# Moving the source-degree norm of a graph layer from the stored node rows into the edge loop

### What is the reference?

```python
def _L0_gnn_ref(h, edge_index, edge_type, relation_emb, ...):
    h_src, r_uv = h_hc[src], r_hc[edge_type]
    m = clifford_linear(h_src * r_uv, msg_w, msg_b)
    gate = sigmoid(r_uv.reshape(E, -1) @ gate_w.T + gate_b)
    m = m * gate
    deg_src = segment_sum(ones, src)                 # counted from the lists
    deg_dst = segment_sum(ones, dst)
    norm = maximum(deg_src[src] * deg_dst[dst], 1.0) ** (-0.5)
    m = m * norm
    h_agg = segment_sum(m, dst)
    return clifford_linear(h_hc + h_agg, upd_w, upd_b)

h = maximum(layernorm(x), 0.0)
x = x + _L0_gnn_ref(h, ...)
```

### What does the change do?

The lots are stored as they come out of the layer norm, with a column of ones at 256. The norm goes to DRAM by itself, as a 258th column, in two transfers whose runs are one 4-byte element each. In the edge loop each chunk's product is multiplied by the gathered norm, which makes three `scalar_tensor_tensor` of one `tensor_tensor`. The steps of the gate chain are issued one by one after the pairs from the 30th on, and the node rows in SBUF are cleared lot by lot.

```diff
 Sizes
+        self.DR = D + 2
 prepare, SyncE
-                def store_lot(n):
-                    lot = DVE_LOTS[n]
-                    sp.wait_ge(dve_rows, n + 1)
-                    sp.dma_start(dram["h_tab"][lot * LOT * P:(lot + 1) * LOT * P, :].rearrange("(t p) d -> p t d", p=P),
+                def store_lot(lot):
+                    sp.wait_ge(h_ready, lot_done(lot))
+                    sp.dma_start(dram["h_tab"][lot * LOT * P:(lot + 1) * LOT * P, 0:z.DX].rearrange("(t p) d -> p t d", p=P),
                                  acc[:, lot * LOT:(lot + 1) * LOT, 0:z.DX]).then_inc(hs_out[batch_of[lot]], 16)
                 for pair in range(PAIRS):
-                    if pair >= MIXED:
-                        sp.wait_ge(norm_col, 1)
-                        while lots < 2 + pair - MIXED:
-                            store_lot(lots)
-                            lots += 1
                     store_pair(pair)
                     if pair + 2 < PAIRS:
                         load_row(pair + 2)
+                    if lots < LOTS and lot_done(lots) <= pair + 2:
+                        store_lot(lots)
+                        lots += 1
...
+                sp.wait_ge(norm_out, 32)
 prepare, ScalarE
-                def scale(n):
-                    lot = ACT_LOTS[n]
...
-                    for k in range(lot * LOT, lot * LOT + LOT):
-                        last = nc.scalar.activation(acc[:, k, 0:D], acc[:, k, 0:D], ACT.Copy, scale=src_norm[:, k:k + 1])
...
+                def store_norm(n):
+                    act.wait_ge(norm_ready, 1)
+                    half = z.NT // 2
+                    act.dma_start(dram["h_tab"][n * half * P:(n + 1) * half * P, z.DX:z.DR].rearrange("(t p) d -> p t d", p=P),
+                                  src_norm[:, n * half:(n + 1) * half].rearrange("p (t d) -> p t d", d=1),
+                                  allow_slow_non_contiguous=True).then_inc(norm_out, 16)
+
+                def gates(n):
+                    if n < z.KT:
...
+                        nc.scalar.activation(junk[n % 2], prod[:, n, 0:D], ACT.Copy, accum_out=logit[:, n:n + 1]).then_inc(logit_ready, 1)
...
                 for pair in range(PAIRS):
...
+                    if GATES <= pair:
+                        gates(pair - GATES)
+                    if MIXED < pair <= MIXED + 2:
+                        store_norm(pair - MIXED - 1)
 prepare, GpSimd
+                nc.gpsimd.memset(acc[:, 0:z.NT, D:D + 1], 1.0).then_inc(ones_col, 1)
...
                 for pair in range(20, PAIRS):
                     add_x(pair)
-                    if pair == PAIRS - 3:
-                        clear(0)
-                clear(1)
-                clear(2)
+                    if pair >= MIXED:
+                        clear(pair - MIXED)
+                for lot in range(PAIRS - MIXED, LOTS - 3):
+                    clear(lot)
 prepare, VectorE
-                nc.vector.tensor_copy(acc[:, 0:z.NT, D], src_norm[:, :]).then_inc(norm_col, 1)
-                for lot in DVE_LOTS:
-                    dve.wait_ge(h_turned, lot_done(lot))
-                    for k in range(lot * LOT, lot * LOT + LOT):
-                        last = nc.vector.tensor_scalar(acc[:, k, 0:D], acc[:, k, 0:D], src_norm[:, k:k + 1], None, ALU.mult)
-                    last.then_inc(dve_rows, 1)
 stage_4
-        hrow = sb("hrow", [P, 2, BODY, z.DX], F32)
+        hrow = sb("hrow", [P, 2, BODY, z.DR], F32)
 stage_4, VectorE
-                        product = ps_rel[q % 2][:, :, 0:z.DX]
-                        nc.vector.tensor_tensor(product, product, hrow[:, odd, places(q), :], ALU.mult).then_inc(msg_ready[q], 1)
+                        for k in range(TRI):
+                            product, rows = ps_rel[q % 2][:, k, 0:z.DX], hrow[:, odd, TRI * q + k, :]
+                            last = nc.vector.scalar_tensor_tensor(out=product, in0=product, scalar=rows[:, z.DX:z.DR],
+                                                                  in1=rows[:, 0:z.DX], op0=ALU.mult, op1=ALU.mult)
+                        last.then_inc(msg_ready[q], 1)
 gnn_layer
-        "h_tab": nc.dram_tensor("h_tab", [z.NP, z.DX], F32).ap(),
+        "h_tab": nc.dram_tensor("h_tab", [z.NP, z.DR], F32).ap(),
```

More of the change, by code:

```diff
@@ L112, in prepare @@
         MIXED = -(-(z.NT - ALONE) * 3 // 5)
-        ACT_LOTS = [5, 7, 10, 12]
-        DVE_LOTS = [lot for lot in range(LOTS) if lot not in ACT_LOTS]
+        GATES = 29
         acc = t["acc"]
@@ L236, in prepare @@
         row_out = [sem(f"row_stored{n}") for n in range(2)]
-        norm_col = sem("norm_col_ready")
-        dve_rows = sem("hs_dve_rows")
-        act_rows = sem("hs_act_rows")
+        ones_col = sem("ones_column_set")
+        norm_out = sem("norm_column_stored")
         batches = [(0, 5), (5, 9), (9, LOTS - 3), (LOTS - 3, LOTS)]
@@ L324, in _ @@
                 lots = 0
+                sp.wait_ge(ones_col, 1)
                 for pair in range(PAIRS):
-                    if pair >= MIXED:
-                        sp.wait_ge(norm_col, 1)
-                        while lots < 2 + pair - MIXED:
-                            store_lot(lots)
-                            lots += 1
                     store_pair(pair)
@@ L333, in _ @@
                         load_row(pair + 2)
-                for n in range(lots, len(DVE_LOTS)):
-                    store_lot(n)
+                    if lots < LOTS and lot_done(lots) <= pair + 2:
+                        store_lot(lots)
+                        lots += 1
                 sp.wait_ge(row_out[0], 16 * (PAIRS // 2 + 1))
@@ L429, in row @@
                     nc.scalar.copy(flat(base_row[:, s, :, :]), ps_out[s][:, :]).then_inc(row_ready, 1)
-                def scale(n):
-                    lot = ACT_LOTS[n]
+                def store_norm(n):
                     act.wait_ge(norm_ready, 1)
-                    act.wait_ge(h_turned, lot_done(lot))
-                    for k in range(lot * LOT, lot * LOT + LOT):
-                        last = nc.scalar.activation(acc[:, k, 0:D], acc[:, k, 0:D], ACT.Copy, scale=src_norm[:, k:k + 1])
[L437 to L441, removed]
+                    half = z.NT // 2
+                    act.dma_start(dram["h_tab"][n * half * P:(n + 1) * half * P, z.DX:z.DR].rearrange("(t p) d -> p t d", p=P),
+                                  src_norm[:, n * half:(n + 1) * half].rearrange("p (t d) -> p t d", d=1),
+                                  allow_slow_non_contiguous=True).then_inc(norm_out, 16)
@@ new lines, in gates @@
+                def gates(n):
+                    if n < z.KT:
+                        if n == 0:
+                            act.wait_ge(prod_ready, 1)
+                        at_least(act, logit_ready, n - 1)
+                        nc.scalar.activation(junk[n % 2], prod[:, n, 0:D], ACT.Copy, accum_out=logit[:, n:n + 1]).then_inc(logit_ready, 1)
+                    elif n == z.KT:
+                        act.wait_ge(logit_ready, z.KT)
+                        nc.scalar.activation(gate[:, :], logit[:, :], ACT.Sigmoid, bias=gate_b[:, :]).then_inc(gate_ready, 1)
+                        act.wait_ge(gate_ready, 1)
+                    elif n <= 2 * z.KT:
+                        k = n - z.KT - 1
+                        nc.scalar.activation(gated[:, k, 0:D], rel[:, k, :], ACT.Copy, scale=gate[:, k:k + 1]).then_inc(gated_ready, 1)
+                    elif n == 2 * z.KT + 1:
+                        nc.scalar.copy(gated[:, :, D], gate[:, :]).then_inc(gated_ready, 1)
+                        act.wait_ge(gated_ready, z.KT + 2)
+                        nc.scalar.copy(t["table"][:, :, 0, :], gated[:, :, :]).then_inc(table_ready, 1)
+                    elif n == 2 * z.KT + 2:
+                        act.dma_start(dram["rg_tab"][0:(z.KT - 1) * P, :].rearrange("(k p) d -> p k d", p=P),
+                                      gated[:, 0:z.KT - 1, 0:z.DR]).then_inc(stored, 16)
+                        act.dma_start(dram["rg_tab"][(z.KT - 1) * P:z.R, :],
+                                      gated[0:z.RL, z.KT - 1, 0:z.DR]).then_inc(stored, 16)
+                    elif n == 2 * z.KT + 3:
+                        nc.scalar.activation(logit[:, 0:1], t["eps"][:, :], ACT.Sqrt)
@@ L448, in _ @@
                 turned_back(0)
-                left, lots = EARLY * PART, 0
+                left = EARLY * PART
                 for pair in range(PAIRS):
@@ L558, in add_x, with clear @@
                     nc.gpsimd.tensor_tensor(base_row[:, s, :, :], base_row[:, s, :, :], x_row[:, s, :, :], ALU.add).then_inc(x_added, 1)
[L560 to L563, removed]
+                def clear(lot):
+                    lot0, lot1 = batches[batch_of[lot]]
+                    pool.wait_ge(hs_out[batch_of[lot]], 16 * (lot1 - lot0))
+                    pool.wait_ge(h_turned, lot_done(lot))
+                    nc.gpsimd.memset(flat(acc[:, lot * LOT:(lot + 1) * LOT, :]), 0.0).then_inc(cleared, 1)
                 for n in range(EARLY + 2):
```

(26 more changed lines are left out.)

### Where does the old version spend its time?

One profiled execution on the slowest core, in us unless ns is written; L12 is line 12 of the kernel. 1 busy time (PEld: TensorE's weight loads), 2 busy tenths in 40 slices (PEclk: granted clock), 3 DMA queues, 4 the chain that ended last, 5 costly groups with the idle time before them and its releaser, 6 DMA issues. The chain is left out here.

```text
span 2346.7 us, 55502 instructions
## 1 busy us (share of the span) xinstructions
PE 2241.1 (96%) x18731; PEld 2190.0 (93%) x18731; DVE 2023.2 (86%) x2734; ACT 1880.0 (80%) x2577; POOL 1646.6 (70%) x1711
## 2 busy tenths in 40 slices
PE   5899389999999999999999999999999999999999
PEld 4789289999999999999999999999999999999987
DVE  8898678888888888888888888888888888888877
ACT  6875478888888888888888888888888888888875
POOL 7733577777777777777777777777777777777731
PEclk9899689999999999999999999999999999999999
DMA  9244944554555555555555555555555555555536
GB/s 311 90 148 146 288 129 132 132 132 132 132 130 138 141 137 139 141 141 138 141 140 138 140 141 140 139 141 137 139 140 137 137 140 137 136 139 139 135 84 208
DMA packets 262813, 340.68 MB, mean 145 GB/s; under 512 B 35381, under 2 KB 210835, under 8 KB 262767
## 3 DMA queue, kind: packets, MB, share of 16 engines
q0 software_dynamic: 76768, 212.01, 34.3%
q1 hardware_dynamic: 180415, 122.83, 17.9%
q10 hardware_dynamic: 5584, 5.24, 0.8%
HBM read 299.66 MB, written 40.29 MB: 145 GB/s over the span
## 5 line engine op out<-in xcount | busy, mean ns | idle before, releaser
L956 POOL DMA_INDIRECT hrow<-h_tab,idx x1563 | 1478.5, 946 | 491.5 <-issue 463.0
L1105 PE MATMUL ps_rel<-table,one 128*128 128x258 f32 x12504 | 1610.2, 285 | 27.5 <-ACT one L1023 23.2
L1105 PEld LDWEIGHTS ps_rel<-table,one 128*128 128x128 f32 x12504 | 1544.8, 190 | 33.1 <-issue 30.7
L1015 ACT ACTIVATE one<-typ_b,rel_id 128x768 fp32r<-128x768 f16 x783 | 675.6, 929 | 2.9 <-DMA typ_b<-typ_row 2.9
L1219 DVE TENSOR_TENSOR ps_rel<-ps_rel,hrow 128x771 f32<-128x771 f32 x521 | 503.6, 967 | 191.4 <-PE ps_rel L1105 168.7
L1008 ACT CAST high<-ps_rel 128x771 fp32r<-128x771 f32 x521 | 419.5, 805 | 307.1 <-DVE ps_rel L1219 306.9
L1023 ACT ACTIVATE one<-one 128x2304 fp32r<-128x2304 f32 x261 | 557.3, 2135 | 0.0
L1225 DVE TENSOR_TENSOR low<-ps_rel,high 128x771 fp32r<-128x771 f32 x521 | 500.1, 960 | 40.5 <-ACT high L1008 23.6
L1124 PE MATMUL ps_sum<-high,member 128*128 128x258 f32 x1563 | 396.7, 282 | 2.4 <-DVE acc L1239 2.4
L1124 PE MATMUL ps_sum<-low,member 128*128 128x258 f32 x1563 | 395.9, 282 | 0.0
L1124 PEld LDWEIGHTS ps_sum<-high,member 128*128 128x128 f32 x1563 | 296.4, 190 | 2.6 <-issue 2.6
(11 more groups left out here) (140 smaller groups left out, 987.9 us busy)
## 6 DMA issues: line engine op xcount, KB each, us to landing
typ_b<-typ_row SPq DMA_DIRECT2D x261, 192.0 KB
hrow<-h_tab,idx POOLq DMA_INDIRECT x1563
base_out<-work SPq DMA_DIRECT2D x49, 256.0 KB, 2.1
work<-in_x SPq DMA_DIRECT2D x48, 256.0 KB, 2.9
acc<-in_x SPq DMA_DIRECT2D x6, 1792.0 KB, 15.3
h_tab<-acc SPq DMA_DIRECT2D x10, 899.5 KB, 10.5
acc<-base_out SPq DMA_DIRECT2D x50, 128.0 KB
out<-acc SPq DMA_DIRECT2D x50, 128.0 KB
```

Of the source, the lines that this page charges most:

```text
L956: nc.gpsimd.indirect_dma_start(rows, None, dram[table], bass.IndirectOffsetOnAxis(ap=index, axis=0)).then_inc(landed, 16)
L1015: last = nc.scalar.activation(one[:, g, k, :].rearrange("p (r n) -> p r n", r=TRI), typ_b[:, g, :, 0:2 * P], ACT.Abs, bias=t["rel_id"][:, ...
L1105: mm = nc.tensor.matmul(ps_rel[q % 2][:, m, 0:z.DM], one[:, g, k, col:col + P], t["table"][:, k, a, :], start=(k == 0 and a == 0), stop=(k ...
```

### How long did it take before?

| what | value |
|---|---|
| median of 3 runs | 2350.2 us (2348.58 to 2351.11) |
| profiled execution, time / span | 2348.42 / 2346.7 us |
| busy: PE, DVE, ACT, POOL | 2241.1, 2023.2, 1880.0, 1646.6 us |
| `prepare`: last VectorE instruction (`flag`) starts | 282.88 us |
| edge loop: VectorE's first instruction / first `relate` | 294.16 / 303.20 us |
| in 1000 to 2200 us: PE, DVE, ACT busy | 1195.61, 1052.65, 1002.06 us |
| in 260 to 300 us: PE busy | 4.70 us |
| q1 queue: packets, share of 16 engines' span | 180415, 17.9% |

### Faster or slower?

The kernel now needs 2.0% more time.

| | before | after |
|---|---|---|
| median | 2349.39 us (2347.46 to 2351.11, 4 runs) | 2395.9 us (2393.77 to 2396.99, 4 runs) |
| profiled span | 2346.7 us | 2395.3 us |
| ratio, 95% interval | | 1.0201 [1.0188, 1.0214] |
| edge loop starts (ScalarE's first index cast) | 294.95 us | 275.98 us |
| first `relate` to the start of the last run of `relate` matmuls | 303.20 to 2275.89: 1972.7 us | 284.22 to 2323.21: 2039.0 us |

The kernel became slower by 46.5 us. In the profiled executions the edge loop starts 19.0 us sooner and takes 66.3 us longer.

The account below looks back on a forecast made before the run. The prediction took the kernel to be bound by its edge loop, with TensorE nearly always busy. It summed 2350 + 65 (loop) - 12 (preparation) = 2403 us and predicted 2400 us, between 2362 and 2440.

Parts of the forecast that it names:

- The mechanism that it named for the loop: Edge loop: the longer multiply lengthens the chain returning to TensorE, which has at most 0.12 us to spare.
- The length of three instructions: Edge loop multiply: one new instruction 0.481 us, two 0.88, three 1.28 us, against 0.96 today; link grows 0.32 us.
- The way for the time to end on the other side: Edge loop: three instructions without 0.12 us start-up each, multiply near 1 us, total 2333 us; faster by over 0.2%: 0.17.
- The loop's term: Edge loop: 0.32 us less spare time leaves some 0.25 us in each of 260 pairs, 65 us slower.
- the step that failed: Edge loop: the second triple of a pair has room for its own 0.32 us, so nothing was charged.
- The preparation: Stage before the edge loop: would end near 282 us, where it took until 294; 12 us gained.
- The estimate for the stage without the small transfers: Preparation: 18.66 us of VectorE scaling and ScalarE's share leave, stores move; stage ends about 25 us sooner.
- 50 to 60 ns: End of preparation: time per 4-byte packet of the norm; 12,544 elements take 40 to 50 us from about 237 us.
- the 13 of the prediction: Preparation: cost of the norm's 4-byte transfers, between the 25 us gain without them and the 12 us forecast.

### Why the prediction came close

The prediction was 2400 us, and 2395.9 us were measured: slower, as forecast, with a net of 46.5 us where 53 (2403 before rounding) had been summed. The mechanism that it named for the loop was the right one. That the sum came so near is in part luck: it charged too much to the first triple of each pair and nothing to the second, and it had the preparation end by another path than it did.

**The main cause.** The edge loop was made longer by 66 us (1972.7 to 2039.0 us) because VectorE's multiply grew from 0.96 to 1.28 us, and that multiply is a link of a chain with almost no time to spare: relate, multiply, split, one-hots, next relate. With the old multiply put back everywhere and all else of the change kept, the loop took 1972.0 us. With ScalarE's one-hot instruction cut from 2.13 to 1.50 us and the long multiply kept, it took 1962.7 us, with VectorE busy for 95% of the time in 1000 to 2200 us and TensorE for all of it. So the loss is latency in that chain, and not the amount of VectorE's work.

**The length of three instructions: right.** It was summed from one of 0.481 us and two of 0.88 us as 1.28 us, and three take 1.27 to 1.28 us. The way for the time to end on the other side, that they would follow each other without start-up, did not happen: each adds 0.40 us, where a third of the single instruction's 0.96 us is 0.32 us.

The Trainium skill says in "VectorE: DVE Perf Modes", section "The TRN2 errata — SBUF-src ops pay a fixed extra latency per instruction", of VectorE and ScalarE instructions that read SBUF: a latency is exposed between instructions, so that a single large tile pays it once and many small tiles pay it each time; it advises tiles of 512 elements and more. The multiply reads one operand from SBUF and the other from PSUM. This case's trace goes the same way: 1.28 us for three of 257 against 0.96 us for one of 771. The kind of instruction changed too, from `tensor_tensor` to `scalar_tensor_tensor`, and no run split the `tensor_tensor` alone, so how much of the 0.32 us comes from the splitting is not shown.

**The loop's term: right in mechanism, near in size by two errors that cancelled.** The prediction charged 0.25 us to each of 260 first triples, 65 us, and said that the second triple of a pair has room for its own 0.32 us. The whole came to 67 us over the loop with the old multiply. But with the long multiply in the first triples alone the loop lost 54 us, 0.21 us each, which is the 0.32 us less all of the 0.12 us to spare that the prediction had read. And in the second triples alone it lost 24 us where nothing was expected: that is the step that failed. What follows the second multiply in VectorE's queue runs without a gap up to the next first multiply. With the long multiply in the second triples alone, that one started 0.50 us after its relate had ended, 0.18 us in the kernel before. Moving 0.92 us of other work out of that stretch gave back 9 of the 24 us. For the other 15 the trace points to ScalarE, which is then still busy behind the late split of the second triple when the next first multiply ends, and to waits of that multiply for gathered rows, 22.1 us in 400 to 2200 us; no run tested either. The delays end in the same chain, which is why 54 and 24 make 67 and not 78. The rows had hinted at it: already in the kernel before, the first multiply began behind a busy VectorE.

**The preparation: 12 us expected, 19.0 measured, by another path.** The edge loop starts at 275.98 us where it was 294.95; in five other runs with this preparation it starts at 278.50 to 283.46. The estimate for the stage without the small transfers, 25 us sooner, was close: with the norm column stored as ones along with the rows, the loop starts at 266.53 us, 28 us sooner. The prediction then let the stage end when the 4-byte elements had landed, near 282 us, at 50 to 60 ns for each. Nothing measured stood behind these 50 to 60 ns. The packets took 18 ns each on their engine, half of the 37 ns that it started from. They were issued at 237.84 and 239.42 us and had landed by 264 us, 26 us in which other transfers used the same engines. And their landing did not end the stage. They delayed the stores of the base rows, for which ScalarE's copy waited 14.6 us instead of 7.3, and held ScalarE's queue for 4.14 us; GpSimd's last additions and clears, which wait for those copies, then ran until 274.80 us. This cost about 10 us, near the 13 of the prediction.

The Trainium skill, in "DMA: Bandwidth & Descriptors", section "Rules for kernel authors", says that a last dimension which is not contiguous becomes one descriptor per element. The trace agrees: ScalarE's DMA queue carries 14512 packets after and 5584 before, 8928 more, although four stores of node rows left it.

### What carries over to other kernels?

An engine's idle share does not say whether it can take more work: follow the instructions that hand a buffer round until they return to the bound engine, and compare that time with the engine's own work for the same stretch. Here the two were within 0.12 us, and 0.32 us more in one link cost 66 us. Do this for every instruction that the queues place ahead of a link too, since work outside the chain lengthens it where an engine runs without a gap. And one instruction over 771 elements, made into three of 257 so that each can use its own scalar, cost 0.32 us here each time it ran.

### What did the runs show of the hardware that was not expected?

The packets of the 4-byte elements moved to DRAM took 18 ns each (21.1% of 16 engines' time in 232 to 300 us, 12576 packets), half of the 37 ns of the average packet of SyncE's queue in the kernel before. From the first issue to the last landing the 12,544 elements took 26 us, with other transfers beside them. The issue of the second such transfer held ScalarE's queue for 4.14 us, where the first took 0.38 us.

TensorE could be kept busy for 1199.98 of 1200 us with VectorE busy for 1140.01 us of them; once the chain was short enough, an engine at 95% was no obstacle.
